# Bias rows' transfer ahead of SyncE's wait for q and k, and the opening's fixed rows split in two

### Which function is being tuned?

```python
# 1. causal self-attention with ALiBi, 32 heads of 32
q, k, v = split(einsum('bsd,od->bso', x, w_qkv) + b_qkv)
scores = einsum('bqhd,bkhd->bhqk', q, k) / sqrt(32) + slopes[h] * positions[key]
scores = where(causal, scores, -1e9)
x = layernorm(x + (softmax(scores) @ v) @ w_out.T + b_out)
# 2. attention to the context, one head of 1024
x = layernorm(x + softmax((x @ Wq.T + bq) @ (ctx @ Wk.T + bk).T / 32) @ ctx)
# 3. feed-forward, 3584 wide, float16 weights
x = layernorm(x + (silu(x @ W_gate.T) * (x @ W_up.T)) @ W_down.T)
```

### What does the change do?

In every step but the first, the transfer of the bias rows moves ahead of SyncE's wait for q and k. In the opening, only place 0 gets its fixed rows before q and k's copies, and without a wait for their landing. The stores of the bias rows to DRAM and place 1's fixed rows come behind those copies. The fixed rows' transfer into the key side now starts below the bias rows, so that the two do not overlap. ScalarE and TensorE wait for the fixed rows at the points where they now need them.

```diff
+        def place_far(unit_par):
+            for n, row in enumerate((BIAS_ROW, TOP_ROW)):
+                far_rows = prob_t[row:P, 0, T * n:T * n + T].unsqueeze(1).broadcast_to([P - row, HG, T])
+                sp.dma_start(stack[row:P, unit_par, n, :, :].bitcast(fp32), far_rows).then_inc(stack_ready, 16)
...
         sp.wait_ge(rows_done, 7)
-        for unit_par in range(2):
-            for n in range(2):
-                far_rows = prob_t[ROWS:P, 0, T * n:T * n + T].unsqueeze(1).broadcast_to([P - ROWS, HG, T])
-                sp.dma_start(stack[ROWS:P, unit_par, n, :, :].bitcast(fp32), far_rows).then_inc(stack_ready, 16)
+        place_far(0)
         sp.wait_ge(bias_rows_done, 2)
-        sp.wait_ge(stack_ready, 64)
         for half in (HI, LO):
             row = BIAS_ROW + half
             sp.dma_start(stack[row:row + 1, 0, 1, :, :].bitcast(fp32), bias_rows[half][0:HG]).then_inc(bias_in, 16)
-        for half in (HI, LO):
-            sp.dma_start(dram["bias_rows"][:, half, :, :], bias_rows[half]).then_inc(bias_rows_stored, 16)
...
                 sp.wait_ge(bias_rows_stored, 32)
+                sp.wait_ge(bias_in, 32)
...
             if has(s, 0):
-                wait(sp, qk_done, s * 2 + 2)
-                for j in range(HG if isinstance(s, int) and s == 0 else HG - 1):
-                    stack_head(s, par, j)
                 if not (isinstance(s, int) and s == 0):
                     wait(sp, t_scored, (s - 1) * HG * 3)
                     sp.dma_start(stack[BIAS_ROW:BIAS_ROW + 2, par, 1, :, :].bitcast(fp32),
                                  dram["bias_rows"][bass.ds(s % NG, 1), :, :, :].rearrange("a n j t -> (a n) j t")
                                  ).then_inc(bias_in, 16)
+                wait(sp, qk_done, s * 2 + 2)
+                for j in range(HG if isinstance(s, int) and s == 0 else HG - 1):
+                    stack_head(s, par, j)
+                if isinstance(s, int) and s == 0:
+                    for half in (HI, LO):
+                        sp.dma_start(dram["bias_rows"][:, half, :, :], bias_rows[half]).then_inc(bias_rows_stored, 16)
+                    sp.wait_ge(stack_ready, 32)
+                    place_far(1)
...
                 if isinstance(s, int) and s == 1 and j == 2:
                     act.wait_ge(bias_rows_stored, 32)
                     act.wait_ge(bias_in, 32)
+                    act.wait_ge(stack_ready, 64)
...
-                    if opening and j == 0:
-                        pe.wait_ge(stack_ready, 64)
+                    if j == 0 and isinstance(s, int) and s <= 2:
+                        pe.wait_ge(stack_ready, 32 * s)
```

### What does the profiler show before the change?

How to read it: one execution, slowest core, us unless ns; L and a number is a source line. 1 busy time by engine, 2 the same in 40 slices (tenths; PEclk the granted TensorE clock), 3 DMA queues, 4 the chain that set the end, 5 groups by cost and what they waited for, 6 DMA issues and landing times.

```text
span 1561.8 us, 23196 instructions
## 1 busy us (share of the span) xinstructions
PE 1502.6 (96%) x7991; PEld 1101.5 (71%) x7991; DVE 659.2 (42%) x1281; ACT 626.8 (40%) x957; POOL 314.7 (20%) x266
## 2 busy tenths in 40 slices
PE   7989998998999999999999999999999999999998
PEld 5777777777777788888888886444458854444786
DVE  4566665665676646752124565322110032212012
ACT  4566565665667533323224432321123322111332
POOL 5343333333356233344300000000000000000000
PEclk8999999999999999999999999999999999999999
DMA  7545344435453622223233321222222214222122
GB/s 238 156 113 129 106 104 125 118 99 132 119 155 96 231 94 84 92 94 121 81 94 94 90 88 54 93 70 81 67 68 74 77 65 149 73 75 93 48 75 94
DMA packets 67056, 160.40 MB, mean 103 GB/s; under 512 B 9670, under 2 KB 10950, under 8 KB 66958
## 3 DMA queue, kind: packets, MB, share of 16 engines
q1 hardware_dynamic: 66412, 158.44, 34.3%
q10 hardware_dynamic: 576, 1.05, 0.2%
HBM read 124.44 MB, written 8.52 MB: 85 GB/s over the span
## 4 chain that ended last, share of the span: by engine, by line
PE 90%; issue 2%; SPq 1%; DMA 1%; DVE 0%; ACT 0%; POOL 0%; POOLq 0%; DVEq 0%; ACTq 0%
PE bank L1872 25%; PE bank L757 17%; PE bank L1283 14%; PE bank L1916 12%; PE bank L1583 11%; PE bank L805 3%; PE bank L768 2%; PE bank L779 2%; DMA stack<-bias_rows 1%; SPq L276 1%; PE bank L1928 1%; PE bank L1601 0%; PE bank L877 0%; PE bank L869 0%; PE bank L1305 0%
## 5 line engine op out<-in xcount | busy, mean ns | idle before, releaser
L1872 PE MATMUL bank<-x2t_hi,gu 128*128 128x512 f16 x896 | 339.6, 379 | 0.0
L1872 PE MATMUL bank<-x2t_lo,gu 128*128 128x512 f16 x896 | 339.6, 379 | 0.0
L618 DVE CUSTOM_DVE_ANT_0 biased_scores<-bank,diagonal 128x512 f32<-128x512 f32 (+3 forms) x256 | 120.3, 488 | 162.2 <-PE bank L768 148.9
L757 PE MATMUL bank<-t_hi,w_hi 128*128 128x512 f32 x408 | 175.7, 431 | 0.3 <-POOL t_lo L422 0.3
L757 PE MATMUL bank<-t_lo,w_hi 128*128 128x512 f32 x408 | 165.7, 406 | 0.0
L757 PE MATMUL bank<-t_hi,w_lo 128*128 128x512 f32 x408 | 164.3, 403 | 0.0
L1916 PE MATMUL bank<-wd,h_hi 128*128 128x512 f32 x416 | 162.2, 390 | 0.0
L1872 PEld LDWEIGHTS bank<-x2t_hi,gu 128*128 128x128 f16 x896 | 87.7, 98 | 105.5 <-issue 0.5
L1916 PE MATMUL bank<-wd,h_lo 128*128 128x512 f32 x416 | 161.9, 389 | 0.0
L1872 PEld LDWEIGHTS bank<-x2t_lo,gu 128*128 128x128 f16 x896 | 87.7, 98 | 105.0
L1782 DVE SCALAR_TENSOR_TENSOR gated<-bank,gated 128x512 f32<-128x512 f32 x56 | 38.7, 691 | 245.4 <-PE bank L1872 245.4
(11 more groups left out here) (176 smaller groups left out, 2497.3 us busy)
## 6 DMA issues: line engine op xcount, KB each, us to landing
gu<-in_gate_up SPq DMA_DIRECT2D x56, 512.0 KB, 3.5
stack<-qk SPq DMA_DIRECT2D x192, 128.0 KB, 2.4
w_raw<-in_wqkv SPq DMA_DIRECT2D x46, 512.0 KB, 3.7
dw_raw<-in_dense SPq DMA_DIRECT2D x42, 512.0 KB, 3.5
ctx_raw<-in_ctx SPq DMA_DIRECT2D x64, 256.0 KB, 2.7
wd_raw<-in_down SPq DMA_DIRECT2D x56, 256.0 KB, 2.7
att_t_scratch<-att_t SPq DMA_DIRECT2D x16, 256.0 KB, 4.2
resid<-in_x SPq DMA_DIRECT2D x2, 2048.0 KB, 10.4
```

Source lines behind the costliest of these rows:

```text
L618: last = nc.vector.tensor_tensor_reduce(out=biased_scores[:, lo:lo + width], in0=score[k][:, lo:lo + width], in1=diagonal[:, T - width:T], ...
L757: last = nc.tensor.matmul(proj[(par + kind) % 2][:, :], w_half[a][:, kind, c, :], x_half[b][:, batch, c, :], start=(n % (3 * C) == 0), sto ...
L1872: last = nc.tensor.matmul(bank[:, :], gu[:, p, g, c, :], x2t_half[half][:, b, c, :], start=(c == 0 and half == HI), stop=(c == C - 1 and h ...
```

### How long did it take before?

| what | value |
|---|---|
| time, median of three | 1569.76 us (1566.8 to 1570.28) |
| the profiled execution's own time / its span | 1563.48 us / 1561.8 us |
| TensorE matmul busy over the span | 1502.6 us (96%) |
| mean granted clock of TensorE | 0.984 |
| clock 265 to 294 us / 323 to 352 us | 0.94 / 1.00 |
| `stack<-qk` copy, issue on SyncE / issue to landing | 602 ns / 2.4 us (median of 192) |
| `stack<-prob_t` copies of the opening, issue to landing | 8.7 us (median of 4; issued from 15.8 us) |
| q and k of unit 0 ready; first of their copies issued | 23.34 us; 30.63 us |
| TensorE's first score matmul of a step to the third piece of the same head | 118.13 to 122.79 us; 238.43 to 244.65 us |

### What did the forecast say?

The prediction took TensorE to bound the attention stage, idle almost only at steps' openings. Waits 39, clock 18 and opening 5.5 us sum to 62.5; 1569.8 less that is 1507, given as 1510 us, range 1498 to 1530.

### Did it help?

The kernel now needs 3.9% less time.

| | before | after |
|---|---|---|
| median time of four | 1568.28 us (1565.93 to 1570.28) | 1507.67 us (1504.41 to 1509.03) |
| span of the profiled execution | 1561.8 us | 1505.3 us |
| TensorE matmul busy | 1502.6 us | 1483.9 us |
| mean granted clock | 0.984 | 0.995 |

The ratio after to before is 0.9611, 95% interval 0.9588 to 0.9634: 60.6 us between the medians. The spans differ by 56.5 us. Of that, 18.7 us is busy time: TensorE did the same 7991 matmuls in less. The other 37.8 us is idle time. The stage behind the attention starts its first weight load at 472.8 us instead of 529.5, so all of the gain lies in the attention.

What follows compares the result with a forecast made beforehand.

Steps and rivals of the forecast that it cites:

- the step of it that failed: Opening: place 1's fixed rows come late and hold ScalarE in the third head; 1 to 2 us given back.
- all 39 us: Fifteen step openings: TensorE's idle time for the bias rows' transfer, 39.1 us, should all go.
- no other wait behind it: Step openings: head 0's three copies, asked for next, land at 114.1 us, still 1.4 us early.
- the 1.3 us before q and k are ready: Step opening: transfer issued near 108.4 us, before k's low half is done, costs about 0.45 us of SyncE's waiting time.
- 18 us forecast: Clock lost behind the openings' waits: 1.6 us at some eleven openings, 0.3 us at the rest, about 18 us.
- 7 of the first copies' 9.0 us: Opening: q and k's copies go out at 23.3 instead of 30.63 us, so 7 of 9.0 us wait go.
- 5.5: Opening's net gain in us: 7 us off the first copies' wait, less 1 to 2 us for ScalarE's hold.
- margin of 3 us: Whole kernel: 1507 us raised to 1510 us, as a second limit may appear right behind.
- sum of 1507: Whole kernel: 1569.8 us less the summed gain of 62.5 us gives 1507 us.
- 62.5: Whole kernel's gain in us: 39 for step waits, 18 for clock, 5.5 for the opening.

### Why was the prediction right, and the step of it that failed?

**The cause of the gain: SyncE issued nine copies before a transfer that TensorE needed first.** In each of fifteen steps the bias rows' transfer stood behind nine copies of q and k, 5.8 us of SyncE's issue time, and TensorE stood idle for it, 39.1 us in all. With the transfer moved ahead in the steps and nothing else changed, the kernel took 1509.29 us against 1567.11 us; with all of the change but that, 1559.77 us. So 57.8 us come with the steps' order alone, where the whole change brought 60.6 us. The prediction took all 39 us away and expected no other wait behind it, since head 0's copies land 1.4 us before TensorE asks. That held: from 56 to 410 us of the new trace TensorE's only wait is 0.3 us.

**What made it late was issue and not data.** With the transfer behind seven copies, TensorE went on 2.33 us after its issue, and with it behind nine 2.51 us; the waits shrank from 2.6 to 1.17 us on average, about the issue time of two copies (0.65 us each). The transfer's place in SyncE's order set its time. The wait for q and k had no part in the cost either: with the transfer behind that wait and ahead of the copies the kernel took 1505.08 us, the same as with it ahead of both. The prediction had let the transfer use the 1.3 us before q and k are ready. That time was there, but it was not needed.

**The clock behind the waits: 18 us forecast, 18.7 us measured.** The forecast took 1.6 us at eleven openings and 0.3 us at four, which makes 18.8 us. Before, the six products behind an opening took 1.39 us at some openings and 2.40 us at others, and the granted clock averaged 0.95 from 64 to 439 us; after, it stands at 1.00 and TensorE's busy time is down from 1502.6 to 1483.9 us for the same matmuls. The runs tie this to the waits: with the steps' order alone, and the old opening, the busy time was 1483.3 us; with the waits back at 36.1 us it was 1503.4 us; with waits of 1.17 us each, 16.4 us together, it was 1486.2 us and the clock 1.00. The Trainium skill, "TensorE: Matmul & The Clock Gate", section "Part 1: The HAM clock gate", says that the clock has two states, 1.2 and 2.4 GHz, and that recent activity of the engine opens the full one; the trace agrees, with the clock at 0.50 in the old kernel's stretch from 36 to 40 us, behind its 9.0 us of idle time, and at 1.00 from 44 us on.

**Shortening the waits by half won more than half.** From no waits at the openings of the steps to 16.4 us of them the time rose by 1526.37 - 1507.67 = 18.7 us. From there to 36.1 us of them, 19.7 us more, it rose by 1559.77 - 1526.37 = 33.4 us, of which 1503.4 - 1486.2 = 17.2 us are slower matmuls. So a microsecond of the longer waits cost 1.7 us, and one of the short ones 1.1 us. The split is rough, as the opening's wait for the row maxima, 4.2 or 6.0 us, differs among these traces.

**The opening: the wait that left was sized well, and the wait that came had another cause.** The prediction let 7 of the first copies' 9.0 us go, and 7.4 went (1.6 us are left). It then gave back 1 to 2 us, because ScalarE would be held for the second place's fixed rows. This is the step that failed. The hold is there, 3.6 us, but with it moved out of the way TensorE still waited 4.9 us for the row maxima. In the kernel after that wait is 4.2 us, and behind it TensorE's clock stood at 0.50 from 48 to 52 us. By the waits alone the opening gained 9.0 - 1.6 - 4.2 = 3.2 us and not 5.5.

What TensorE waited for were two transfers of 4 KB, issued right behind four loads of x (1 MB together) and two loads of weights (512 KB each). From 36 to 50 us the DMA engines are almost always busy, and the low half of the row maxima is used 7.7 us after its issue. With the four loads of x moved behind it, it was used 3.5 us after its issue and the wait was gone, though a new wait of 2.6 us for the next unit's copies came. With the loads left in place, in the run that had the bias rows' transfer behind the wait for q and k, TensorE happened to come 3.6 us later, and SyncE issued the low half 4.8 us behind the last load of x instead of 1.9: it was used 3.5 us after its issue, without a wait. So it was the loads just ahead that made these transfers late; how much of it the loads of x made, and how much the loads of weights, is not shown. The prediction had counted what the change put into SyncE's queue, but not that the loads already there would fall just ahead of the row maxima once TensorE came 7 us earlier. The Trainium skill, "DMA: Bandwidth & Descriptors", section "Queues, rings and completion order", says that on each DMA engine descriptors are consumed in ring order; the 7.7 us agree with that, and the 2.33 us behind seven copies show that it costs little where the engines have time.

**A wait that was not named.** At 422.17 us TensorE waits 3.4 us for a low half of x that GpSimd makes; before it was 0.3 us. It stands in the run with the steps' order alone too (3.4 us), and with 16.4 us of waits left it is 2.1 us. GpSimd's part of this late step is a second limit that the old waits had hidden. The prediction's margin of 3 us between its sum of 1507 and the 1510 it gave stood for something of this kind.

**Luck in the sum.** The sum of 1507 lies within 1 us of the median, closer than its parts are. In the two traces the parts are 39.1 us of waits at the steps, 18.7 us of clock and 3.2 us at the opening, less 3.1 us for GpSimd's wait and 1.4 us of smaller waits: 56.5 us, where the forecast had 62.5. The medians are 60.6 us apart, because the profiled execution of the kernel before was one of its faster ones, 1563.48 us against a median of 1568.28.

**What stays open** is the opening's exact share: 7.3 us with the later waits in place (1567.11 to 1559.77), but on top of the steps' order only 1.6 us by the medians (1509.29 to 1507.67) and 3.3 us by the ratios to the kernel before (0.9632 to 0.9611). Executions of one kernel lie 1 to 8 us apart, so the runs do not tell these apart. The first copies' wait also varies from 1.3 to 2.8 us among traces whose code is the same up to there.

### What carries over to other kernels?

When an engine waits at the same point of every step for a small transfer, read what the issuing queue did just before: a transfer needed first belongs ahead of those needed later, and the move costs only its own issue, 0.3 us here, so long as the copies behind it still arrive in time. Price such a wait with the clock behind it, by comparing the same matmuls after openings where the granted clock fell and where it did not. When a stage starts earlier, list again what stands ahead of each small transfer in its queue, as a bulk load that used to be long done may now be just in front.

### What did the runs show that was not expected?

A wait of 1.17 us at fourteen openings left the clock at 1.00, and waits of 2 to 3.6 us at the same openings brought it down behind most of them, so shortening the waits to less than half won more than half of their cost (33.4 of 52.1 us). And a small transfer (16 KB) took 2.3 us from issue to use behind seven copies of 128 KB, but another (4 KB) 7.7 us behind loads of 256 and 512 KB: the copies are issued one by one each 0.65 us and drain as they come, while from 40 to 48 us of the new trace the loads keep the DMA share at 0.95 and above.
